# Key scores ahead of the weighted values in each attention step

### What is the reference?

```python
logits = jnp.einsum('bhqd,bhkd->bhqk', Q, K) / scale
logits = logits * scale_matrix
attn = jax.nn.softmax(logits, axis=-1)
out = jnp.einsum('bhqk,bhkd->bhqd', attn, V) * (1.0 + yellow * eps_adaptive)
```

### What does the change do?

In each step, block 0 of the key scores is put ahead of the weighted values of two steps before (and, in step 3, ahead of the transposition of the previous pair's output). Nothing else is changed: the same instructions, banks and waits.

```diff
             for s in range(PAIRS):
                 for step in range(TPB):
                     of, at = searched(s, step)
+                    key_scores(s, step, 0)
                     if s or step >= LAG:
                         before = TPB * s + step - LAG
                         weigh_values(before // TPB, before % TPB)
                     if step == OUT_STEP and s:
                         turn_out(s - 1)
-                    key_scores(s, step, 0)
                     if of < PAIRS:
                         search(of, 2 * at)
                     if step == MOST_STEP and s + 1 < PAIRS:
```

### What does the profiler show before the change?

How to read it: one execution, slowest core, us unless ns; L and a number is a source line. 1 busy time by engine, 2 the same in 40 slices (tenths; PEclk the granted TensorE clock), 3 DMA queues, 4 the chain that set the end, 5 groups by cost and what they waited for, 6 DMA issues and landing times. The chain is left out here.

```text
span 3711.2 us, 54032 instructions
## 1 busy us (share of the span) xinstructions
PE 3382.9 (91%) x20436; PEld 2184.6 (59%) x20437; DVE 2263.4 (61%) x2737; ACT 1716.7 (46%) x3176; POOL 400.9 (11%) x474
## 2 busy tenths in 40 slices
PE   6699999999999999968884999999999996899985
PEld 3333333333333333325653999999999996566654
DVE  4588888888888888516886344434344442444434
ACT  3267777777777777733231222222232222322223
POOL 1000000000000000011220111111111110343320
PEclk9789999999999999959997999999999996899997
DMA  4601122111111121020000000000000006111123
GB/s 146 147 14 27 27 33 33 27 26 27 27 27 27 30 34 15 1 85 0 0 0 24 1 0 0 0 0 0 0 0 0 0 0 244 34 45 45 45 70 102
DMA packets 68484, 126.23 MB, mean 34 GB/s; under 512 B 12544, under 2 KB 43392, under 8 KB 64896
## 3 DMA queue, kind: packets, MB, share of 16 engines
q1 hardware_dynamic: 61440, 105.58, 12.2%
q0 software_dynamic: 6912, 18.88, 1.7%
HBM read 89.56 MB, written 34.60 MB: 33 GB/s over the span
## 5 line engine op out<-in xcount | busy, mean ns | idle before, releaser
L511 DVE TENSOR_REDUCE top<-search 128x2 f32<-128x1024 f32 x1024 | 1207.3, 1221 | 163.5 <-PE search L550 159.2
L497 ACT ACTIVATE probs<-scoresT 128x512 f32<-128x512 f32 x2048 | 1065.1, 602 | 352.1 <-PE scoresT L561 349.8
L561 PE MATMUL scoresT<-qst,kst 49*128 49x512 f32 x2048 | 760.1, 456 | 27.5 <-ACT probs L497 9.1
L561 PEld LDWEIGHTS scoresT<-qst,kst 49*128 49x128 f32 x2048 | 345.6, 189 | 679.8 <-ACT probs L497 596.3
L550 PE MATMUL search<-kst,qst 48*128 48x512 f32 x2048 | 634.2, 450 | 40.5 <-DMA kst<-k_parts 20.3
L575 PE MATMUL outT<-probs,vstage 128*32 128x512 f32 x4096 | 561.8, 621 | 1.1
L550 PEld LDWEIGHTS search<-kst,qst 48*128 48x128 f32 x2048 | 284.1, 190 | 79.2 <-DVE top L511 36.3
L458 POOL COPY vstage<-values 128x272 f32<-128x272 f32 x32 | 13.6, 426 | 1417.3 <-PE outT L575 1320.2
L1103 DVE COPY attn<-B 128x1024 f32<-128x1024 f32 x32 | 39.2, 1225 | 207.9 <-PE B L1228 207.9
L575 PEld LDWEIGHTS outT<-probs,vstage 128*32 128x32 f32 x4096 | 82.5, 109 | 137.9 <-ACT probs L497 78.7
L1703 PE MATMUL m_first<-e_w,m_xT 128*128 x288 | 137.2, 599 | 0.3 <-issue 0.3
(11 more groups left out here) (284 smaller groups left out, 5270.5 us busy)
## 6 DMA issues: line engine op xcount, KB each, us to landing
kst<-k_parts SPq DMA_DIRECT2D x192, 128.0 KB, 5.0
qst<-q_parts SPq DMA_DIRECT2D x192, 64.0 KB, 4.2
e_w<-in_L_ffn_W SPq DMA_DIRECT2D x3, 4096.0 KB, 28.1
q_parts<-parts SPq DMA_DIRECT2D x16, 512.0 KB, 3.2
k_parts<-parts SPq DMA_DIRECT2D x16, 512.0 KB, 4.8
back<-y_rows SPq DMA_DIRECT2D x16, 512.0 KB, 8.8
xs<-in_L_attn_x SPq DMA_DIRECT2D x2, 2048.0 KB, 13.8
x_rows<-xs SPq DMA_DIRECT2D x1, 4096.0 KB, 14.5
```

Of the source, the lines that this page charges most:

```text
L497: nc.scalar.activation(probs[:, kt % RING, b], bank_of(("keys", s, QB * kt + b))[:], ACT.Exp).then_inc(p_ready, 1)
L511: v.reduce_max(both, bank_of(("search", s, i))[:], AX.X).then_inc(two_used, 1)
L561: nc.tensor.matmul(bank_of(what)[:], kst[HALF * g:HALF * g + STACK + 1, s % RING, P * kt:P * kt + P], qst[HALF * g:HALF * g + STACK + 1, s ...
```

### What were the times without the change?

| what | value |
|---|---|
| median of 3 runs | 3713.98 us (3707.38 to 3714.71) |
| the profiled execution | 3713.03 us, span 3711.2 us |
| PE (TensorE matmul), busy | 3382.9 us, 91% |
| PEld (TensorE weight load), busy | 2184.6 us, 59% |
| DVE (VectorE), busy | 2263.4 us, 61% |
| ACT (ScalarE), busy | 1716.7 us, 46% |
| from 700 to 1000 us: PE, DVE, ACT busy | 294.52, 266.21, 231.70 us |
| granted TensorE clock from 700 to 1000 us | 1.00 of full speed |

### What happened to the run time?

The kernel now needs 2.1% more time.

The changed kernel takes 3788.66 us (median of 4 executions, 3774.48 to 3801.74), against 3711.01 us before (also a median of 4): the ratio is 1.0206, with a 95% interval of 1.0171 to 1.024. That is 78 us slower, where 113 us were forecast; the time lies in the forecast range. The profiled execution is the slowest of the four, 3801.74 us, so its parts add up to 88.7 us more than those of the profiled execution before (3713.03 us).

What follows compares the result with a forecast made beforehand. It took a loop of waits through three shared PSUM banks as the bound: 0.83 + 0.52 + 0.12 + 0.43 + 1.00 = 2.90 us a step, 0.23 more, about 113 us in all. Forecast: 3827 us, between 3775 and 3850.

Steps and rivals of the forecast that it cites:

- ScalarE's gap would not close: In each step's exponentials: ScalarE still waits, as block 0 needs the bank of block 1, whose exponential ends late.
- Block 3 no longer waits: In the key scores: block 3's wait for a bank moves to block 0, with the slower block 1 in the loop.
- The new loop's first term: From the group's first load, a search, to block 1's exponential: 0.83 us, block 1 ending at 0.73, exponential 0.10 later.
- The other terms: Rest of the step's loop: exponential 0.52, next block 0 0.12, weighted values 0.43, to the next search load 1.00 us.
- The number of steps: Steps that carry searches and so lengthen: about 500 of 512, for about 113 us over the kernel.
- the copy of the outputs once a pair: ScalarE's output copy, once a pair: claimed to fit into ScalarE's gap; no size given.
- The rival: Block 1 ends much earlier, block 0's bank is free: about 0.15 us less a step, 77 us, 3637 us; faster 0.1.

### Why was the prediction right in its direction and too large in one term?

**The main cause.** The key scores write three banks in turn, so the next step's block 0 needs the bank of this step's block 1. With block 0 in front of the weighted values, the weighted values wait for it, and it waits for block 1's exponential. Block 1 is made only after the weighted values and one search. So the step became the loop search load, block 1, its exponential, next block 0, weighted values: 0.77 + 0.52 + 0.13 + 0.43 + 0.99 = 2.84 us in the trace, against 2.67 before, where block 0, first behind the weighted values, and its exponential closed the loop. Over pairs 1 to 29, 46.52 us in place of 43.73 each, this is 79.3 of the 88.7 us by which the profiled executions differ. Shown by runs: with block 1's exponential cut to half its columns (in pairs 1 to 31) the changed kernel fell from 3788.66 to 3673.85 us; with block 0's cut alike it stayed at 3794.77 us. A third run moved only what comes first behind the weighted values: with block 1 put ahead of the search that stood there, the changed kernel took 3679.65 us.

**That ScalarE's gap would not close: right.** The change looks as if it let ScalarE go on with block 0 while the weighted values run, and it does: block 0's exponential now follows block 3's at once. But then ScalarE waits for block 1 instead, 0.78 us a step, after 0.60 to 0.73 for block 0. Work was moved across the wait and the wait stayed. Block 3 no longer waits, as forecast. The Trainium skill (Perfetto Trace Analysis, Optimization Strategy) says that consistent bubbles, the same gap over and over on an engine that should be saturated, can mean that there is not enough SBUF or PSUM for the next tile. The trace agrees as far as it goes: the load of the next block 0 stands 0.65 us idle until ScalarE has read a bank of `scoresT`, step after step.

**The new loop's first term: too large.** From the group's first load to block 1's exponential 0.83 us were forecast, and 0.77 measured. The step of the forecast that failed is that "the exponential can start 0.10 later, as it did behind block 0". Behind block 1 it starts 0.03 us after the end that the matmul's record gives (871.68 + 0.40 to 872.11). The other terms held within 0.01 us. (Of these, the 0.52 us of an exponential and the 0.12 behind it are one measured stretch, 0.65 us from its start to the next load; a lone exponential's record lasts 0.60 us, so that the split is a matter of reading and the sum is not.) So the step grew by 0.17 and not 0.23 us. Over 490 steps that is 29 us, most of the difference between the 113 us forecast and the 78 measured. In the order of before with block 0 put behind the first search, the term was 0.83 us and the kernel took 3838.0 us, 118 more than the kernel before beside it: the forecast term is exactly that of block 0 in second place, and block 1 is quicker.

**The number of steps: slightly too high.** "About 500 of the 512 steps" carry searches, it said; it is 490, as the searches run six steps ahead and the last 22 steps have none. The sum used 490 all the same: 0.23 x 490 is 113, and 0.23 x 500 would be 115. Without a search the loop is short again: there block 1 comes first behind the weighted values, and two of these steps of the changed kernel start 2.61 us apart at the full clock:

```profile
1635.51 2.07 ACT L497 ACTIVATE probs<-scoresT 128x512 f32<-128x512 f32 x4 [0.53 <-PE scoresT L561]
1638.12 2.07 ACT L497 ACTIVATE probs<-scoresT 128x512 f32<-128x512 f32 x4 [0.55 <-PE scoresT L561]
```

The last pair did not get longer (63.22 us before, 62.17 after), as nearly all of it runs at half the clock in both. The forecast had no term for the clock: it fell sooner in the changed kernel, and the pair before the last, part of it without searches, took 48.47 us in place of 43.65.

**That the copy of the outputs once a pair would cost nothing new: right.** It falls into ScalarE's gap between block 0 and block 1; the steps around it stay 2.84 us long, and what a pair has above its 16 plain steps is nearly the same in both kernels, 1.1 us after (46.52 less 16 x 2.84) and 1.0 before (43.73 less 16 x 2.67).

**The rival, that block 1 ends earlier and the kernel gets faster: did not happen.** By the records block 1 ended 0.74 us behind the first load of its group (871.34 to 872.08), against 0.73 before; only its exponential started 0.06 us sooner than forecast, not enough to free block 0's bank in time. But with block 1 in first place the kernel took 3679.65 us, 0.9902 of the kernel before beside it: the way to the faster side was a second move, not this one. About two fifths of that gain in the profiled executions are the clock's, in the last pair.

### What carries over to other kernels?

With a ring of banks, follow the loop: block, its reader, the block that takes the same bank, all that the in-order engine does from there to the first block again. Moving a block ahead of a long operation helps only if the block whose bank it takes is itself made early; put that block first behind the long operation. To find which reader sets a step, shorten one of several equal ones at a time: the one in the loop gave all its time back here (0.21 us a step), and block 0's, outside it, nothing.

### What did the runs show of the hardware?

**The place in the group and the block both count, separately.** From the first load behind the weighted values to the exponential: block 0 first 0.60 us, block 0 second 0.83, block 1 first 0.54, block 1 second 0.77. Second place costs 0.23 us and block 0 costs 0.06 more than block 1. Block 0 uses rows 0 to 48 of the array and block 1 rows 64 to 112, and ScalarE waits for two counts ahead of block 0's exponential and for one ahead of block 1's; the runs don't tell these apart, so the cause of the 0.06 us is open. By the records it lies behind the end of the matmul: from there to the exponential it is 0.10 and 0.09 us for block 0 (871.61 to 871.71 in the kernel before, 871.34 to 871.43 with it in second place) and 0.05 and 0.03 for block 1 (870.68 to 870.73 with it first, 872.08 to 872.11 in the changed kernel). These ends are modelled, so this is a hint only.

**TensorE's clock fell behind the end of the searches, and when it fell differed from kernel to kernel.** The kernel before, from the end of the searches into the first step of the last pair, and in the last pair (PE, PEld, DVE, ACT and POOL busy, clock):

```profile
1547.00:1564.00 17.00, 13.80 (x76) 4.32 (x75) 0.00 (x0) 13.46 (x27) 0.00 (x0) 1.00 0.01 1
1567.00:1625.00 58.00, 53.52 (x174) 14.36 (x177) 0.92 (x3) 29.08 (x56) 0.00 (x0) 0.50 0.00 0
```

The changed kernel, where it had fallen before the last pair began:

```profile
1632.00:1649.00 17.00, 15.03 (x68) 3.91 (x60) 0.00 (x0) 10.88 (x21) 0.00 (x0) 0.71 0.00 0
1650.00:1711.00 61.00, 57.36 (x191) 15.05 (x188) 0.92 (x3) 31.50 (x60) 0.00 (x0) 0.50 0.00 0
```

The kernel with block 1 first behind the weighted values, in the last pair, with the copies of the outputs that bound it:

```profile
1534.00:1577.00 43.00, 36.77 (x191) 10.74 (x191) 0.92 (x3) 31.17 (x61) 0.00 (x0) 0.89 0.00 0
1534.27 0.60 ACT L483 ACTIVATE oT<-outT 128x512 f32<-128x512 f32 x1
1578.28 0.60 ACT L483 ACTIVATE oT<-outT 128x512 f32<-128x512 f32 x1 [2.15 <-PE outT L575]
```

The changed kernel with half of block 1's exponential, alike:

```profile
1551.00:1587.00 36.00, 32.32 (x187) 9.64 (x188) 0.92 (x3) 27.52 (x60) 0.00 (x0) 1.00 0.00 1
1550.74 0.60 ACT L483 ACTIVATE oT<-outT 128x512 f32<-128x512 f32 x1
1587.88 0.60 ACT L483 ACTIVATE oT<-outT 128x512 f32<-128x512 f32 x1 [1.19 <-PE outT L576]
```

At 0.50, which is 1.2 of 2.4 GHz, the last pair takes 62 to 63 us; with the clock held most of the way it took 1578.28 - 1534.27 = 44.0 us, and 37.1 us where it never fell. So 19 of the 47.8 us by which the kernel with block 1 first is shorter than the kernel before, and 25 of the 128.9 us that halving block 1's exponential gave back, lie in this one pair, in the profiled executions. Nearly all of it is the clock's: the shorter step alone (2.61 for 2.67 us, and 0.21 us less) would give 1 and 3 us in 16 steps.

These are single executions, and those of one kernel differ in the same way: the changed kernel took 3774.48 us at a mean granted clock of 0.954, 3785.14 at 0.951, 3792.18 at 0.948 and 3801.74 at 0.943. So the profiled execution, the slowest, also has the lowest clock, and the 88.7 us hold more of the clock than the 78 us between the medians; the profiled execution with block 1 first is the fastest of its four, so that 19 us may be more than is usual. The Trainium skill (TensorE: Matmul & The Clock Gate, Part 1: The HAM clock gate) says that the gate is set by how busy the array has been recently, and that only two levels exist. The rows shown agree on the two levels: 1.00 and 0.50, with values between them (0.71, 0.89) only in windows that a fall lies in. Why the same stretch held the clock in one kernel and lost it in another was not isolated.
